# Attention kernel on eight cores: values of a pair of heads summed in PSUM before they are copied, and skewed loads issued one by one behind later stores

### What does this kernel compute?

```python
y = conv1d(x, W, taps=5) + b                     # 64 x 252 x 128
h = relu(batchnorm(y))                           # moments over all 64 sequences
n = layernorm(h)
q, k, v = n @ Wq + bq, n @ Wk + bk, n @ Wv + bv  # 8 heads of 16
p = pos_emb @ Wp + bp                            # 511 relative positions
bd = rel_shift((q + bias_v) @ p.T)[..., :252]    # each row shifted by its own query's place
scores = ((q + bias_u) @ k.T + bd) / 4
h = h + softmax(scores) @ v @ Wo + bo
n2 = layernorm(h); return h + ffn(n2)            # ffn changes columns 128 up only: with D = 128 it returns n2
```

### What does the change do?

It does two things.

**Values.** The values of the even and of the odd head of a pair, of all 8 steps that write the same 4 x 128 columns, now accumulate in PSUM. `o_p` is two sides of 64 rows; each takes one "whole" (one a of one pair of heads: 4 steps of the even head, 4 of the odd). So there is one copy at the end of a whole, two instructions of 32 x 512, and no add. The last pair's last two wholes are kept in quarters of 2 steps, with two instructions of 32 x 256 each, so that the end can start as before. TensorE's instructions stay the same in number and size; only where they write, their start and stop flags, and which copy they wait for change.

**Loads.** load_bd(h, 0) is issued behind the store of chunk 2h + 3, and load_bd(h, 1) behind the store of chunk 2h + 4, for h from 1 to 13. Half 0's loads stay where they are; after the last store (chunk 31) and load_bd(14, 0) come load_bd(14, 1), (15, 0) and (15, 1). The query loads stay behind the same stores, now also behind a load_bd.

```diff
-    LAST_ADDED = (N // 2 - 5, N // 2 - 4, N // 2 - 1, N // 2)
+    WHOLE = s.H - 2
+    COPIED_AFTER = (*range(2 * HALF_STEPS - 1, 2 * HALF_STEPS * WHOLE, 2 * HALF_STEPS), N - 11, N - 9, N - 3, N - 1)
+    LAST_ADDED = tuple(range(WHOLE + 1, WHOLE + QUARTERS + 1))
...
-        def value_rows(i):
-            return slice(2 * s.DK * i, 2 * s.DK * (i + 1))
+        def value_rows(side, i):
+            return slice(STACK * side + 2 * s.DK * i, STACK * side + 2 * s.DK * (i + 1))
+
+        def value_place(n):
+
+            whole, x = divmod(n, 2 * HALF_STEPS)
+            x %= HALF_STEPS
+            if whole < WHOLE:
+                return whole, whole % 2, x
+            return WHOLE + 2 * (whole - WHOLE) + x // 2, x // 2, x % 2
...
             for c in range(CHUNKS * HALVES):
                 store_raw(c)
                 half, late = divmod(c, CHUNKS)
-                if half >= 1 and late == 0:
-                    load_bd(half - 1, 0)
-                    load_bd(half - 1, 1)
-                elif half >= 1:
+                if c == CHUNKS:
+                    load_bd(0, 0)
+                    load_bd(0, 1)
+                elif late == 0 and half > CHUNKS:
+                    load_bd(half - 2, 1)
+                elif late and half >= 1:
+                    if half > 1:
+                        load_bd(half - 1, 0)
                     pair, rest = divmod(half, 4)
                     if pair and rest in (1, 2) and 2 * pair + rest + 1 < s.H:
                         load_queries(2 * pair + rest + 1)
+            load_bd(HALVES - 2, 1)
             load_bd(HALVES - 1, 0)
             load_bd(HALVES - 1, 1)
...
                 wait_weights(pe, n)
-                wait(pe, o_copied, n // 2 - 1)
+                copy, side, x = value_place(n)
+                wait(pe, o_copied, copy - 1)
...
-                place = s.TT * (n % 2)
+                place = s.TT * x
...
-                        last = nc.tensor.matmul(o_p[value_rows(i + 2 * (n // 2 % 2)), place:place + s.TT], v_sb[:, b, j, head // 2, cols],
-                                                e_t[:, n % 2, c:c + s.TT], start=(j == 0), stop=(j == 1))
+                        last = nc.tensor.matmul(o_p[value_rows(side, i), place:place + s.TT], v_sb[:, b, j, head // 2, cols],
+                                                e_t[:, n % 2, c:c + s.TT], start=(head % 2 == j == x == 0),
+                                                stop=(head % 2 == j == 1), skip_group_check=True)
...
-            def copy_values(m):
-                head, a = half_of(m // 2)
-                f = 2 * a + m % 2
-                dve.wait_ge(o_ready, 2 * (m + 1))
+            def copy_values(n):
+
+                head, a, batches = step(n)
+                copy, side, x = value_place(n)
+                dve.wait_ge(o_ready, n + 1)
                 rows = slice(2 * s.DK * (head // 2), 2 * s.DK * (head // 2 + 1))
-                a, batches = quarter(f)
-                if head % 2:
-                    dve.wait_ge(o_copied, m - 1)
-                for i in range(2):
-                    to = o_tiles[rows, a, batches.start + i:batches.stop:2, :]
-                    src = o_p[value_rows(i + 2 * (m % 2)), 0:2 * s.TT].rearrange("p (b t) -> p b t", b=2)
-                    if head % 2 == 0:
-                        last = nc.vector.tensor_copy(to, src)
-                    else:
-                        last = nc.vector.tensor_tensor(to, to, src, ALU.add)
+                for i, b in enumerate(batches):
+                    to = o_tiles[rows, a, b - 2 * x:b + 1:2, :]
+                    last = nc.vector.tensor_copy(to, o_p[value_rows(side, i), 0:s.TT * (x + 1)].rearrange("p (b t) -> p b t", t=s.TT))
                 last.then_inc(o_copied, 1)
...
-                if 6 <= n and n % 2 == 0:
-                    copy_values((n - 6) // 2)
+                if n - 5 in COPIED_AFTER:
+                    copy_values(n - 5)
```

### Where does the old version spend its time?

The page is one execution under the profiler, slowest core; times in us unless marked ns, Lnnn a source line. Parts: engine busy times, 40 slices in busy tenths (PEclk is TensorE's granted clock), DMA queues, the critical chain, the costliest instruction groups (busy, mean ns, idle before and its releaser), DMA issues.

```text
span 319.0 us, 5676 instructions; the slowest of 8 cores (312.0 to 319.0 us)
## 1 busy us (share of the span) xinstructions
PE 282.1 (88%) x1762; PEld 205.9 (65%) x1762; DVE 232.6 (73%) x643; ACT 167.4 (52%) x476; POOL 106.8 (33%) x129
## 2 busy tenths in 40 slices
PE   3999999999999996696969999898999889977980
PEld 2778788888888885445746665555666556644750
DVE  3679999999650033966574778867897899898985
ACT  2543440330200023694577768777787888754772
POOL 8200000040000003312824755349454875553520
PEclk9999999999999998588995979799599999999996
DMA  7973942510000000006789777999898989877104
GB/s 171 313 213 107 285 156 70 224 50 5 1 1 2 0 0 1 2 0 164 180 238 262 207 197 198 286 295 276 264 253 249 312 221 281 251 228 226 44 18 114
DMA packets 40949, 50.75 MB, mean 159 GB/s; under 512 B 2904, under 2 KB 38584, under 8 KB 39992
## 3 DMA queue, kind: packets, MB, share of 16 engines
q1 hardware_dynamic: 40396, 50.14, 54.3%
q10 hardware_dynamic: 524, 0.25, 0.3%
HBM read 28.35 MB, written 18.86 MB: 148 GB/s over the span
## 4 chain that ended last, share of the span: by engine, by line
DMA 25%; DVE 9%; PE 8%; ACT 6%; issue 4%; SPq 1%; DVEq 0%; ACTq 0%
DMA scratch_scores<-raw_sb 18%; DMA bd<-scratch_scores 7%; ACT e_sb L1269 3%; PE e_p L1182 2%; DVE x_neg L1337 2%; DVE e_t L985 2%; DVE y L1356 2%; PE o_p L1199 2%; ACT raw_sb L1255 1%; SPq L1045 1%; PE s_p L1153 1%; DVE y L1354 1%; PE o_p L1169 1%; PE raw_p L1137 1%; PE raw_p L1220 1%
## 5 line engine op out<-in xcount | busy, mean ns | idle before, releaser
L1099 POOL TENSOR_TENSOR e_sb<-e_sb,inverse 128x504 f32<-128x504 f32 x64 | 65.7, 1027 | 68.8 <-DVE inverse L1326 66.0
L1269 ACT ACTIVATE e_sb<-x_neg,neg_max 128x252 f32<-128x252 f32 x128 | 63.5, 499 | 32.9 <-DVE neg_max L1337 29.5
L348 PE MATMUL gram_p<-x_parts 128*128 128x512 f32 (+1 forms) x312 | 77.7, 357 | 0.0
L348 PEld LDWEIGHTS gram_p<-x_parts 128*128 128x128 f32 x312 | 58.4, 188 | 10.6 <-issue 1.3
L1337 DVE CUSTOM_DVE_ANT_0 x_neg<-s_p,bd 128x252 f32<-128x252 f32 x128 | 48.2, 414 | 19.9 <-DMA bd<-scratch_scores 15.4
L1182 PE MATMUL e_p<-ident,e_sb 128*128 128x128 f32 x256 | 44.9, 302 | 6.0 <-DVE e_t L985 4.6
L1119 PE MATMUL raw_p<-p_stack,q_stack 64*128 64x272 f32 x114 | 37.0, 381 | 9.0 <-ACT raw_sb L1255 5.8
L1199 PE MATMUL o_p<-e_t,v_sb 128*32 128x128 f32 x512 | 42.5, 290 | 0.2 <-ACT e_t L985 0.2
L1182 PEld LDWEIGHTS e_p<-ident,e_sb 128*128 128x128 f32 x256 | 30.7, 152 | 17.6 <-issue 7.5
L351 PE MATMUL gram_p<-x_parts 128*128 128x512 f32 x104 | 41.1, 395 | 0.0
L985 DVE COPY e_t<-e_p 128x512 f32<-128x512 f32 x56 | 38.2, 682 | 3.6 <-PE o_p L1199 1.5
(11 more groups left out here) (178 smaller groups left out, 346.2 us busy)
## 6 DMA issues: line engine op xcount, KB each, us to landing
scratch_scores<-raw_sb SPq DMA_DIRECT2D x32, 544.0 KB, 8.2
bd<-scratch_scores SPq DMA_DIRECT2D x32, 504.0 KB, 5.9
x_raw<-in_x_chunks SPq DMA_DIRECT2D x4, 1536.0 KB, 7.1
q_stack<-parts SPq DMA_DIRECT2D x18, 128.0 KB, 6.6
x_raw<-in_x_chunks SPq DMA_DIRECT2D x2, 768.0 KB, 8.3
x_raw<-in_x_chunks SPq DMA_DIRECT2D x1, 1280.0 KB, 13.7
x_in<-in_x_own SPq DMA_DIRECT2D x4, 256.0 KB, 7.4
p_stack<-pos_parts SPq DMA_DIRECT2D x24, 32.0 KB, 1.8
```

Of the source, the lines that this page charges most:

```text
L348: nc.tensor.matmul(gram_p[bank][:, 0:2 * lags * s.D], high, data[:, t + lag:t + lag + lags, :, :].rearrange("p t a c -> p (t a c)"), start ...
L1099: nc.gpsimd.tensor_tensor(data, data, inverse[:, n % E_SLOTS, :].unsqueeze(2).to_broadcast([s.TT, 2, s.T]), ALU.mult).then_inc(normed, 1)
L1269: nc.scalar.activation(e_sb[:, n % E_SLOTS, a, 0:s.T], x_neg[:, n % 2, a, :], ACT.Exp, scale=-1.0, bias=neg_max[:, n % 2, a:a + 1], accum_ ...
```

### What were the times without the change?

| what | value |
|---|---|
| time, median of 3 runs | 321.13 us (319.75 to 325.04) |
| time of the profiled execution | 320.81 us |
| its span, slowest core (core 4) | 319.0 us |
| spans of all cores | 312.0 to 319.0 us |
| TensorE, VectorE, ScalarE, GpSimd busy | 282.1, 232.6, 167.4, 106.8 us |
| mean granted TensorE clock, core 4 | 0.926 |

### Faster or slower?

Run time went down by 4.9%.

The changed kernel takes 308.53 us (median of 4 runs, 303.61 to 322.46) against 321.12 us of the kernel before. The ratio is 0.951, with a 95% interval of 0.942 to 0.960. The profiled execution took 303.61 us, at a span of 301.8 us on its slowest core, core 1.

What follows compares the result with a forecast made beforehand. It took SP's ring of loads and stores to bound the kernel, and the traffic next: span 319.0 - 11.6 (traffic) - 0.9 (end) = 306.5 us, with 1.8 us around it 308.3, stated as 308; range 300 to 315.

Steps and rivals of the forecast that it cites:

- the sum: Whole kernel: span 319.0 - 11.6 - 0.9 = 306.5 us, with 1.8 us around it 308.3 us.
- the traffic's pace: Attention halves: after the change transfers set the pace at 2.02 us a step, time 304 to 314.7 us; chance 0.66.
- the first rival: Attention halves: traffic is no limit, the engines pace at 1.75 us a step, time 294 to 303 us; chance 0.10.
- SP's ring: SP's queue before the change: two loads issued, then a wait for a store's landing, 9.5 us a turn of 4 steps.
- What is late next: the traffic: Halves 1 to 14: 29.5 MB at 281.5 GB/s take 104.8 us, so half 14 starts 11.6 us earlier.
- Lead and landing: Loads of bd: landing 7.4 us against a lead of 5 steps less 1.4 us allows 1.76 us a step.
- The time of 313.5: Loads of bd: with 1.8 us more landing, 9.2 us in all, 2.12 us a step and 313.5 us.
- The signs that it named: Profile after: SP's store waits under 20 us, 275 to 290 GB/s, half 14 near 277, VectorE busy 15 us less.
- full windows: Two profile windows with DMA share 0.99, at 278 and 285 GB/s, taken as the rate that the traffic can reach.
- Values: VectorE: 26.8 us of instructions go and 11.5 come, 15.3 us less, none of it on the path.
- Half 1 and the end: Half 1 starts at 172.1 as before, bounds 2 us either way; after half 14's first addition, -0.9 us for a copy.

Runs made afterwards that it cites:

- the loads alone: The kernel before the change with only the new order of loads on SP, its copies and adds of values kept: 307.02 us, ratio 0.958.
- The values alone: The changed kernel with the old order of loads on SP, so only the values accumulate in PSUM: 324.59 us, ratio 1.006.
- the last experiment: The changed kernel with position groups one chunk further ahead, query casts every second step, copies of values in 8 pieces: cores 0 to 3 span 302.6 us.
- the kernel with the late pair: The changed kernel with both loads of a half issued together behind the store of chunk 2h + 3: 318.17 us, ratio 0.989.

### Why was the prediction right, and where not?

**The time** was forecast at 308 (300 to 315), from the profiled execution at 308.3. The median is 308.5; the profiled execution took 303.6. So the median was met, and the profiled execution was 4.7 us faster than the sum; two terms of it missed. That the median fits to 0.5 us is luck: its four runs took 303.6, 306.9, 310.2 and 322.5 us, and by the ratio, 0.951, the time is 305. The range and the verdict held, but the mechanism that had 0.66 of the chances, the traffic's pace, is not what gives the time. It came out between the forecast and the first rival because the engines are slower than that rival priced them.

**SP's ring** was read rightly. The 78 us of waits fell to 7.9; the loads alone give a ratio of 0.958 beside 0.951 with both parts. The values alone, with the ring left, give nothing. That two further chunks, four steps, are needed between a store and its reader was not right: with one chunk less, and 60 us of waits, the kernel lost 3 us on cores 0 to 3.

**"What is late next: the traffic"** is the step that failed. It was priced at 281.5 GB/s, 104.8 us for the 13 halves, from two windows with share 0.99. They took 98.3 us at 301 GB/s, and one experiment kept 315 to 329 over 70 us. A share of 0.99 was no sign of capacity: with shares of 1.03 to 1.08 cores moved 301 to 329 GB/s. And the traffic is not what sets most of the pace: loading half the rows from half 4 on, a quarter fewer bytes, gives 3 us of span, and a half still takes 7.28 us. The term came out at -18.1 us against -11.6; half 1's +1.0 and the end's missing -0.9 bring the profiled execution back to 4.7 us under the forecast.

HBM Reference of the Trainium skill has about 358 GB/s for each core of a pair that streams together; the figure stands in its section Specifications (TRN2), not in Access, which the prediction names. The most that a stretch of 70 us showed here is 329, so the trace stays below it but nearer to it than to the 281.5 of the sum; that the traffic would then be no limit holds within the 3 us that fewer bytes gave, and less well (5.3 us) once the engines' lumps are spread.

**The first rival** (engines pace) had 0.10. Its mechanism is the one that holds in the main, its price was wrong: 1.75 us a step, where the engines' schedule takes 7.28/4 = 1.82 with key tiles, casts and copies, the changed kernel with its waits for bd 1.89, and the first halves more (half 1 to half 2 took 7.7 to 8.8 us on cores 0 to 3). The forecast left GpSimd out: four casts in a row make 2.08 us a step and cost 1.1 us in the half where they were followed. With the casts apart and fewer bytes the pace was 1.75.

**Lead and landing.** Landing was taken at 7.4 us and is 8.1; the lead of 5 steps less 1.4 us is 5 x 1.89 - 1.4 = 8.05 us. They meet, which fits the 6.8 us of waits for bd that are left, 1.3 us the longest. The price of too little lead is shown by loads one chunk further: 3.5% slower than before. (The time of 313.5 that the prediction gives for a landing of 9.2 us is 313.7 by its own terms; nothing hangs on it.)

**The signs that it named.** SP's waits under 20 us, stores and loads in turn about 4 us apart, short waits for bd and VectorE's 15 us all came. The traffic did not: 301 GB/s instead of 275 to 290, and half 14's first addition at 271.4 instead of 277. On four of the other seven cores it came at 265.9 to 269.96, before 270, which the prediction had called the sign that its full windows were not full. They were not.

**Values.** VectorE was to lose 15.3 us and lost 15.8; 32 x 512 was taken at 0.68 us and measures 0.686, by the group of the changed kernel from 176 to 290 us:

```profile
L1367 DVE COPY y<-o_p 32x512 f32<-32x512 f32 x12 | 8.2, 686 | 0.4
```

That it is off the path held, more than was said: VectorE's old 1.87 us a step left room enough, and the kernel with it shows fewer waits for bd (3.8 us); the medians of the two, 307.0 and 308.5, do not part them.

**Half 1 and the end.** Half 1 began at 173.07 instead of 172.1, within its bounds. From half 14's first addition to the end are 30.4 us, not 29.6: the 0.9 us of the copy that went did not come. From 270.9 to 286.0 us the chain that ended last is TensorE's alone, steps of 1.6 us with two projections of 1.1 us between, so a copy gone from VectorE saves nothing there.

**The sum** by what was measured: +1.0 - 18.1 - 0.1 = -17.2 us, the 319.0 to 301.8.

Left open: what holds halves at 7.4 and 7.7 us where no lump is known but two key tiles (2 x 0.5 us on 6.4), and why values only is slower than before by 0.6%. Its granted clock is lower (0.911 against 0.926 in the mean). In its profile the 13 halves are no slower (107.6 to 113.2 us against 110.3 to 116.4) and the waits for bd are much the same (16.1 us against 15.4), so it does not show why.

### What carries over to other kernels?

When an in-order queue issues both the writer and the reader of a buffer, count what stands between them: a reader too close behind its writer turns the landing of a transfer into the period of the loop, here 9 us a half where the engines needed 7.3, and one independent transfer more in between makes that period go away. Compare the length of that turn with the engines' pace, not the queue's waits: 60 us of them cost 3. The room on the other side, from the issue to the first use, has to stay above the landing time, which rose here from a median of 5.9 to 8.1 us when the pauses in the queue went. A DMA share near 1 did not mean that the rate was exhausted (0.99 at 278 GB/s, 1.06 at 325); take bytes away before calling a stage bound by traffic.

### What was not expected of the hardware?

The DMA share read 0.99 at 278 to 285 GB/s before the change and 1.06 at 325 GB/s in the last experiment, with the same sizes of transfers. In the kernel with the late pair a wait of 2.67 us for bd was followed by 8 us and more at a granted clock of 0.50, and that core took 5.9 us more than core 3 over three halves, the wait included; a wait of 2.72 us on core 7 was followed by 4 us at 0.50. TensorE: Matmul & The Clock Gate, Part 1, (The HAM clock gate), of the Trainium skill has the same two levels, 1.2 GHz when the engine has been idle and 2.4 GHz when it is kept busy; the rows above agree, 0.50 and 1.00.
